# Halves of 440 columns in place of 456 in a seven-product matrix scheme, with a wider plain block

## The diff under test

```diff
-HALF = 456
+HALF = 440
 OUT0 = D - 2 * HALF
 CW = R + EG + OUT0
```

## The computation

```python
# first layer, adapter a = itok[b]
h = x @ cond_W.T + cond_bias + scale[a] * (x @ cond_A[a].T) @ cond_B[a].T
# second layer
weights, selected = top_k(h @ gate_w.T, 2);  weights = softmax(weights)
w_full = sum(one_hot(selected) * weights)
low = einsum('bsd,erd->ebsr', h, lora_A)
out = x + h @ base_w.T + base_b + 2.0 * einsum('ebsr,eor,bse->bso', low, lora_B, w_full)
```

## The kernel as it stood

| | before |
|---|---|
| median of 3 runs | 348.23 us (348.02 to 348.3) |
| profiled execution, its own time | 347.82 us |
| its span in the trace | 346.0 us |
| TensorE busy | 341.4 us (99%), 1896 matmuls |
| VectorE busy | 215.7 us (62%) |
| ScalarE busy | 100.3 us (29%) |
| GpSimd busy | 96.3 us (28%) |
| TensorE in the chain that ended last | 93% |
| mean DMA rate over the span | 128 GB/s |

### Its profile

The page is one execution under the profiler, slowest core; times in us unless marked ns, Lnnn a source line. Parts: engine busy times, 40 slices in busy tenths (PEclk is TensorE's granted clock), DMA queues, the critical chain, the costliest instruction groups (busy, mean ns, idle before and its releaser), DMA issues.

```text
span 346.0 us, 5143 instructions
## 1 busy us (share of the span) xinstructions
PE 341.4 (99%) x1896; PEld 310.8 (90%) x1896; DVE 215.7 (62%) x561; ACT 100.3 (29%) x230; POOL 96.3 (28%) x101
## 2 busy tenths in 40 slices
PE   8999999999999999999999999999999999999995
PEld 7999999999999998899899899889889889989984
DVE  4997889875954296738447555654654753834722
ACT  5663122032233231413413323322421331341110
POOL 3002603623957470500500500320140050050000
PEclk9999999999999999999999999999999999999999
DMA  8952685462170596260150033034034026012002
GB/s 243 289 201 85 208 304 199 162 273 80 61 224 3 203 417 259 74 196 0 61 170 40 33 123 114 21 105 147 1 116 154 0 72 198 1 61 89 0 31 92
DMA packets 20733, 44.21 MB, mean 128 GB/s; under 512 B 4579, under 2 KB 12003, under 8 KB 20452
## 3 DMA queue, kind: packets, MB, share of 16 engines
q1 hardware_dynamic: 20418, 43.75, 36.0%
q10 hardware_dynamic: 290, 0.14, 0.2%
HBM read 27.54 MB, written 16.64 MB: 128 GB/s over the span
## 4 chain that ended last, share of the span: by engine, by line
PE 93%; DMA 3%; DVE 3%; ACT 0%; issue 0%; DVEq 0%; SPq 0%
PE ps L1066 37%; PE ps L987 26%; PE ps L1019 12%; PE ps L978 7%; PE ps L1047 6%; DMA x_raw<-xT 3%; PE ps L1031 3%; PE ps L959 1%; DVE s L251 1%; DVE x L251 1%; PE ps L1043 0%; PE ps L996 0%; PE ps L1028 0%; DVE o_sb L895 0%; ACT x L248 0%
## 5 line engine op out<-in xcount | busy, mean ns | idle before, releaser
L987 PE MATMUL ps<-wf_hl,wc_hl 128*128 128x456 f32 (+1 forms) x504 | 89.4, 339 | 0.0
L987 PEld LDWEIGHTS ps<-wf_hl,wc_hl 128*128 128x128 f32 x504 | 82.7, 188 | 6.4
L1019 PE MATMUL ps<-g,x 128*128 128x264 f32 x384 | 49.8, 285 | 0.0
L1019 PEld LDWEIGHTS ps<-g,x 128*128 128x128 f32 x384 | 48.7, 188 | 0.7
L1066 PE MATMUL ps<-back,s 128*128 128x456 f32 x192 | 45.1, 370 | 0.0
L1066 PEld LDWEIGHTS ps<-back,s 128*128 128x128 f32 x192 | 35.5, 188 | 4.2
L708 DVE SCALAR_TENSOR_TENSOR bsum<-wf_hl,bc,bsum 128x456 f32<-128x456 f32 (+1 forms) x48 | 35.7, 788 | 0.5 <-DVE tmp L784 0.2
L1066 PE MATMUL ps<-back,x 128*128 128x456 f32 x144 | 33.8, 370 | 0.0
L472 POOL TENSOR_TENSOR x_raw<-x_raw 128x512 f32<-128x512 f32 x8 | 10.3, 1290 | 77.4 <-DVE x L251 77.4
L248 ACT ACTIVATE s<-x_raw 128x512 fp32r<-128x512 f32 x32 | 19.2, 628 | 41.8 <-POOL x_raw L476 21.0
L1066 PEld LDWEIGHTS ps<-back,x 128*128 128x128 f32 x144 | 26.6, 188 | 2.5
(11 more groups left out here) (102 smaller groups left out, 443.9 us busy)
## 6 DMA issues: line engine op xcount, KB each, us to landing
x_raw<-xT SPq DMA_DIRECT2D x8, 1024.0 KB, 5.4
back<-t_dram SPq DMA_DIRECT2D x7, 912.0 KB, 8.5
t_dram<-stg SPq DMA_DIRECT2D x2, 2280.0 KB, 7.6
out<-o_sb SPq DMA_DIRECT2D x16, 256.0 KB, 2.1
out<-o_sb SPq DMA_DIRECT2D x16, 228.0 KB, 2.0
wc_raw<-wc SPq DMA_DIRECT2D x6, 512.0 KB, 3.5
wf_raw<-wf SPq DMA_DIRECT2D x5, 580.0 KB, 4.7
t_dram<-stg SPq DMA_DIRECT2D x2, 912.0 KB, 4.4
```

Source lines behind the costliest of these rows:

```text
L987: ins = pe.matmul(block_sums(q, b), wc_hl[q % 2][:, a, k * P:(k + 1) * P], wf_moving[b][:, m, k, :], start=(k == 0 and n == 0), stop=(k == ...
L1019: ins = pe.matmul(ps[CONV_BANK[h]][:, 0:CW], x[:, 2 * h + i % 2, a, i // 2, :], g[:, m, i, :], start=(i == 0 and n == 0), stop=False, skip ...
```

## On the chip

Run time stayed within half a per cent, up by 0.34%.

| | before | after |
|---|---|---|
| median of 8 runs on one chip | 348.18 us (347.73 to 348.47) | 349.21 us (348.72 to 350.42) |
| ratio | | 1.0034 [1.0024, 1.0044] |
| profiled execution, its own time | 347.82 us | 348.85 us |
| its span | 346.0 us | 347.1 us |
| TensorE busy | 341.4 us | 341.8 us |

The change costs 1.0 us. A batch's length is the time from its first L1019 matmul to that of the next batch. The trace splits its own 1.1 us into 0.11 us in the weight stage, 0.50 us in the first batch alone, and 7 x 0.067 = 0.47 us in the later ones. TensorE is busy for only 0.4 us more, so part of the loss is idle time.

What follows compares the result with a forecast made beforehand. TensorE, never idle, was to bound the kernel: first blocks add 5.4 us, products give back 4.5 to 4.7, the weight stage adds 0 to 0.2, summing to +0.7 to +1.1 us; forecast 349.0 us (348.5 to 350.1).

Steps and rivals of the forecast that it cites:

- TensorE has no idle time and its own sum decides: Whole kernel: TensorE sets the end, busy 27.70 us of a batch's 27.70 and all of the first stage.
- The price of columns: TensorE's matmuls: 0.42 ns a column between 456 and 512 columns, 0.44 ns between 264 and 456.
- the count of columns alone: TensorE's matmuls, priced at 0.417 ns a column without any change in fixed cost: +0.64 us.
- The two ways in which the fixed cost of a matmul might jump: TensorE: 296 columns carry the larger fixed cost, 2 us more; or 440 columns the smaller, 5.7 us less, about 343 us.
- VectorE and ScalarE stay hidden: Batches: both busy little over half of a batch, so wider first-block splits and narrower operand splits add no time.
- the transfers stay hidden: DMA: transfers some per cent larger or smaller stay behind TensorE's work and add no time.

## Looking back

### Why the forecast held in sum, and which step of it failed

The forecast was 349.0 us (348.5 to 350.1) and slower; measured were 349.21 us and a ratio of 1.0034 [1.0024, 1.0044]. The sum came out right, with one step wrong, and in part by luck: the columns were priced 0.1 to 0.5 us too high, and a wait of 0.4 us was put at nothing.

**Main cause of the outcome.** Of 1.0 us, about 0.6 us are TensorE's own: wider first blocks cost slightly more than narrower products save. The other 0.4 us stand in the first of the eight batches, where TensorE waits longer for DMA transfers that got slower although they got smaller. In the two traces the weight stage grew by 0.11 us, each of the seven later batches by 0.067 us, and the first batch by 0.50 us, of which 0.07 us are columns. Within that batch the wait for the transfers grew by 0.63 us (from 0.31 to 0.94), and 0.22 us of delay that the kernel before has in the first ten microseconds of the batch went away.

**That TensorE has no idle time and its own sum decides** held for the weight stage and the later batches. In the first batch it was only nearly true: an expert product already started about 0.5 us late before the change, and 0.9 us late after it. The 99% busy of the whole span hid this, and so did the window from which the prediction was read: it is the second batch.

**The price of columns** held. The wider first blocks were to cost 5.4 us. With the products at 440 columns, a batch took 27.77 us with first blocks of 296 columns and 27.09 us with 264, so they cost 0.68 us a batch and 5.4 us over eight. The narrower products were to give back 4.5 to 4.7 us and gave 0.61 us a batch, 4.9 us in all. The net of columns is thus 0.07 us a batch, 0.5 us over eight, and 0.6 us with the weight stage. The forecast of +0.7 to +1.1 us for columns and fixed cost together was too high; the count of columns alone, +0.64 us, was the better of its two figures. The size of the saving on the products was its small error.

**The two ways in which the fixed cost of a matmul might jump** did not come about. 296 columns take 136.1 ns, 12.8 ns over their columns at full clock (264 columns: 11.5 ns), and 440 take 200.0 ns, 16.7 ns over, as 456 do. The Trainium skill, "TensorE: Matmul & The Clock Gate", section "Back-to-back issue gap", gives an isolated gap of N/2.4 + 2.5 ns at the full clock. The trace agrees with its slope at the wide end (56 columns between 456 and 512 cost 23 ns), not with its constant, which is 11.5 to 16.7 ns in this stream of 1,896 matmuls with as many weight loads; whether the loads are the reason isn't shown.

**That VectorE and ScalarE stay hidden**, as both were said to be busy for little over half of a batch, held. The rows give 15.71 and 8.05 us of 27.70, so over half is right for VectorE (57%) and not for ScalarE (29%). One wait of the first batch for VectorE, 0.28 us ahead of a transpose in the kernel before, even went away with the change.

**That the transfers stay hidden** failed. The prediction gave their size, some per cent larger or smaller, and no place where TensorE might wait for them. The seven transfers that bring the spilled right operands back shrank from 912 to 880 KB and landed after a median of 9.4 us in place of 8.5, because from 116 to 120 us, as they start, they moved 201 GB/s in place of 321. The next batch's load of `x` queues behind them and landed after 10.6 us in place of 9.8. ScalarE and VectorE split that `x` ahead of the second tile's expert weights, so TensorE's expert product waited for a transfer that it has no use for.

That this chain is the cause, and not an accident of one execution, three changes to the kernel show. With 440 columns and the rows of the spilled operands in DRAM laid 912 words apart again (only their stores, which end 40 us earlier, change with it), the transfers landed after 8.2 us and the first batch fell from 28.8 to 27.77 us, the length of every other batch. It is even shorter than the 28.32 us of the kernel before: without the slow start, transfers that are 224 KB smaller in all land an estimated 0.55 us sooner (at 415 GB/s). That is one execution; the slow start itself stands in all five traces with the short pitch (3.9 to 4.1 us from the first packet of the first transfer to its last) and in none of the three with the long one (3.0 to 3.2 us). With the split of `x` moved behind the expert weights, the first batch took 28.08 us at 440 and 28.12 us at 456 columns: the difference of 0.50 us was gone. Both keep 0.3 to 0.4 us of other delays over their later batches (27.76 and 27.70 us). And with 32 columns of every first block left out, each later batch shortened by 0.68 us and the first by nothing (28.70 us against 28.69 us in the rerun of the changed kernel), which a stage bound by columns would not do.

The timed runs are of the same direction but do not prove it alone: with the split moved the 440 kernel took 348.79 us (ratio 1.0011 [0.9994, 1.0028]), with the old pitch 348.78 us (1.0022 [1.0004, 1.0039]), and a rerun of the changed kernel 349.08 us (1.0024 [1.0011, 1.0038]). The end of the weight stage moves by up to 1.5 us between the profiled executions of these 440 kernels (first matmul of the first batch at 120.2 to 121.7 us), more than the 0.4 us in question; the lengths of the batches are the sharper measure.

### What to carry to other kernels

When a constant sets both the columns of matmuls and the layout of spilled data, forecast the two apart: cost the columns from two widths in the trace, and then look for the batch in which a load stands near the path, the first one above all, whatever the mean busy share says. A scratch tensor's pitch in DRAM need not follow the size of what is stored in it, and is worth trying by itself. Where two engines split the next batch's input ahead of something that TensorE needs now, a late load is a wait of this batch, and moving the split only pays if nothing further on is delayed by it: at 456 columns it gave 0.2 us of an expected 0.5 us.

### What the runs showed of the hardware

- A smaller transfer was slower. The first of seven transfers, reads of 128 x 2 rows of 3,520 bytes, 7 x 3,520 = 24,640 bytes apart in DRAM from one partition to the next, ran at about 264 GB/s for 2 us with the DMA engines over 90% busy; the same rows at a pitch of 25,536 bytes ran at 408 GB/s. From its first packet to its last the first transfer took 3.9 to 4.1 us in five traces with the short pitch, 3.0 to 3.2 in three with the long one. The transfers behind it ran at about 400 GB/s and more at either pitch, but for a dip to 257 GB/s when the operand that is otherwise first was issued third. All five traces of kernels with the short pitch had a median landing of 9.4 to 9.8 us, the one of 440 columns with the long pitch 8.2, and the two of 456 columns 8.5 and 8.3.
- The Trainium skill, "DMA: Bandwidth & Descriptors", section "Latency and other measured facts", reports a loss of rate at row pitches in DRAM of large powers of two (207 GB/s at 512 KiB, 103 at 4 MiB), full rate again (214) with 4 KiB of padding, and 97 GB/s with 192 bytes of it. The runs here show a loss at a pitch far smaller and no power of two, mended with 896 bytes of padding; whether it has the same cause isn't shown.
- The cost of a matmul over its columns is larger for the wide ones in these streams: 11.5 ns at 264 columns, 12.8 at 296, 16.7 at 440, at 456 and at 512, all at the full clock of 2.4 GHz.
